# Weight loads that wait for the third x tile, and five weights in 40 pieces

## What was changed

The weight loads on GpSimd wait until the third x tile is in. The fifth x tile is issued before the bias. The first four stores of x plus bias are issued by SyncE, each with a semaphore of its own. On VectorE some of the statistics' last steps (nmr_of) and the copies xf change places. The other five weights load in 40 pieces of one eighth each, one with each of groups 8 to 47, where they loaded whole with groups 8, 12, 16, 20 and 24.

```diff
--- before.py
+++ after.py
@@ -137,6 +137,7 @@
     dW = {n: sem("dW_" + n) for n in ("wq", "wo", "wr", "wkf", "wvf")}
     dWk, dWv = [sem("dWk%d" % i) for i in range(4)], [sem("dWv%d" % i) for i in range(4)]
     dX = [sem("dX%d" % i) for i in range(NX)]
+    dYS = [sem("dYS%d" % i) for i in range(FIRST)]
     dYB = [sem("dYB%d" % i) for i in range(NX)]
     dXN = [sem("dXN%d" % i) for i in range(2)]
     dY = [sem("dY%d" % i) for i in range(2)]
@@ -163,15 +164,27 @@
     def bank_v(gg):
         return {1: 4}.get(gg, 2)
 
+
+    def stored_one(e, gg):
+        if gg < FIRST:
+            e.wait_ge(dYS[gg], 16)
+        else:
+            e.wait_ge(dYB[gg % NX], 16 * ((gg - FIRST) // NX + 1))
+
     def stored(e, total):
-        for i in range(NX):
-            e.wait_ge(dYB[i], 16 * ((total - i + NX - 1) // NX))
+        for gg in range(total - NX, total):
+            stored_one(e, gg)
 
 
     def sync_prog(e):
+        def store_base(gg):
+            e.wait_ge(gXB, gg + 1)
+            e.dma_start(y_h[gg // NG, (gg % NG) * 128:(gg % NG + 1) * 128, :], x_tm[gg % NX]
+                        ).then_inc(dYS[gg], 16)
+
         def load_x(gg):
             if gg >= NX:
-                e.wait_ge(dYB[gg % NX], 16 * (gg // NX))
+                stored_one(e, gg - NX)
             e.dma_start(x_tm[gg % NX], x_h[gg // NG, (gg % NG) * 128:(gg % NG + 1) * 128, :]
                         ).then_inc(dX[gg % NX], 16)
 
@@ -180,11 +193,14 @@
         load_x(1)
         load_x(2)
         load_x(3)
+        load_x(4)
         e.dma_start(bo_bc, bo_h.to_broadcast([128, C])).then_inc(dC, 16)
-        load_x(4)
         e.dma_start(mur_sb, mur_h).then_inc(dMU, 16)
         e.dma_start(muk_sb, muk_h).then_inc(dMU, 16)
+        store_base(0)
         for gg in range(5, NGG):
+            if gg - 4 < FIRST:
+                store_base(gg - 4)
             load_x(gg)
         for ti in range(NTILE):
             q = ti % 2
@@ -287,7 +303,7 @@
                 m = 2 * (gg - NG - 2)
                 if m == 0:
                     e.wait_ge(vKM, 1)
-                    e.wait_ge(dW["wo"], 16)
+                    e.wait_ge(dW["wo"], 128)
                 else:
                     e.wait_ge(aM, m)
                 fold(m, 6)
@@ -349,7 +365,7 @@
             e.wait_ge(dXF[q], 16 * (ti // 2 + 1))
             if ti == 0:
                 for n in ("wq", "wr", "wkf", "wvf"):
-                    e.wait_ge(dW[n], 16)
+                    e.wait_ge(dW[n], 128)
             for j in range(8):
                 b = bank(ti, "q", j)
                 for c in range(NCH):
@@ -456,20 +472,20 @@
         sums(1)
         aggr(1)
         nmr_of(0)
+        nmr_of(1)
         sums(2)
         aggr(2)
-        nmr_of(1)
         xf(0)
+        nmr_of(2)
         sums(3)
         aggr(3)
-        nmr_of(2)
         xf(1)
         nmr_of(3)
         sums(4)
         aggr(4)
         xf(2)
+        nmr_of(4)
         xf(3)
-        nmr_of(4)
         for gg in range(2):
             for h in range(2):
                 kfeat(gg, h)
@@ -754,6 +770,7 @@
 
 
     def gps_prog(e):
+        e.wait_ge(dX[2], 16)
         for n, done in (("wk", dWk), ("wv", dWv)):
             for i in range(4):
                 e.dma_start(WT[n][:, 2 * i:2 * i + 2, :], w_h[n][:, 2 * i:2 * i + 2, :]).then_inc(done[i], 16)
@@ -772,17 +789,18 @@
         for gg in range(NGG):
             e.wait_ge(aXN, gg + 1)
             e.tensor_tensor(x_tm[gg % NX], x_tm[gg % NX], bo_bc, ALU.add).then_inc(gXB, 1)
-            e.wait_ge(gXB, gg + 1)
-            e.dma_start(y_h[gg // NG, (gg % NG) * 128:(gg % NG + 1) * 128, :], x_tm[gg % NX]
-                        ).then_inc(dYB[gg % NX], 16)
+            if gg >= FIRST:
+                e.wait_ge(gXB, gg + 1)
+                e.dma_start(y_h[gg // NG, (gg % NG) * 128:(gg % NG + 1) * 128, :], x_tm[gg % NX]
+                            ).then_inc(dYB[gg % NX], 16)
             if gg > 0:
                 add_k(gg - 1)
             if gg % 4 == 3:
                 e.wait_ge(vXF, gg + 1)
                 e.dma_start(xnT_h[gg // 4], XF[(gg // 4) % 2][:, :, 16:528]).then_inc(dXN[(gg // 4) % 2], 16)
-            if gg in (8, 12, 16, 20, 24):
-                n = ("wo", "wq", "wkf", "wr", "wvf")[gg // 4 - 2]
-                e.dma_start(WT[n], w_h[n]).then_inc(dW[n], 16)
+            if 8 <= gg < 48:
+                n, c = ("wo", "wq", "wkf", "wr", "wvf")[(gg - 8) // 8], gg % 8
+                e.dma_start(WT[n][:, c, :], w_h[n][:, c, :]).then_inc(dW[n], 16)
         add_k(NGG - 1)
         stored(e, NGG)
         for gg in range(NGG):
```

## What the kernel has to compute

```python
xn = layernorm(x)
# attention, 16 heads of 64, with qf = elu(xn @ wq.T) + 1, kf = elu(xn @ wk.T) + 1, v = xn @ wv.T
k_sum = sum(kf, over tokens);  kv = einsum('bhsd,bhse->bhde', kf, v)
attn = (einsum('bhsd,bhde->bhse', qf, kv) / (sum(qf * k_sum) + 1e-6)) @ wo.T + bo
# feed-forward: x_prev is xn shifted by one token
xr = mu_r * xn + (1 - mu_r) * x_prev;  xk = mu_k * xn + (1 - mu_k) * x_prev
ffn = sigmoid(xr @ W_r.T) * (square(relu(xk @ W_k.T)) @ W_v.T)
y = x + attn + ffn
```

## Baseline

| | before |
|---|---|
| time, median of 3 runs | 1773.64 us (1711.19 to 1792.97) |
| profiled execution: time | 1709.18 us |
| profiled execution: span of the slowest core | 1707.6 us |
| spans of the 8 cores | 1701.6 to 1707.6 us |
| TensorE (PE) busy | 1656.5 us, 97% |
| VectorE (DVE) busy | 966.4 us, 57% |
| ScalarE (ACT) busy | 762.6 us, 45% |
| GpSimd (POOL) busy | 394.7 us, 23% |
| transfers by software queue (GpSimd) | 98.58 MB |
| transfers by hardware queue (SyncE) | 50.90 MB |

### Its profile

The page is one execution under the profiler, slowest core; times in us unless marked ns, Lnnn a source line. Parts: engine busy times, 40 slices in busy tenths (PEclk is TensorE's granted clock), DMA queues, the critical chain, the costliest instruction groups (busy, mean ns, idle before and its releaser), DMA issues.

```text
span 1707.6 us, 26122 instructions; the slowest of 8 cores (1701.6 to 1707.6 us)
## 1 busy us (share of the span) xinstructions
PE 1656.5 (97%) x8384; PEld 780.4 (46%) x8384; DVE 966.4 (57%) x1658; ACT 762.6 (45%) x1265; POOL 394.7 (23%) x289
## 2 busy tenths in 40 slices
PE   3999999999999899999999999989999999999997
PEld 1455555555554344444444444434444444444443
DVE  3556566656565655555555645565565555646552
ACT  2455545555554434516345163433615436254360
POOL 2667665766673000000000000000000000000000
PEclk9999999999999899999999999999999999999999
DMA  9579894444442031231321313212131221312113
GB/s 197 173 206 225 229 263 164 155 178 161 161 167 105 25 50 43 33 62 38 50 48 28 62 38 50 50 25 50 26 74 38 38 50 26 74 38 38 26 26 50
DMA packets 51221, 151.15 MB, mean 89 GB/s; under 512 B 4240, under 2 KB 20624, under 8 KB 50448
## 3 DMA queue, kind: packets, MB, share of 16 engines
q0 software_dynamic: 24656, 98.58, 25.5%
q1 hardware_dynamic: 26432, 50.90, 9.7%
HBM read 80.26 MB, written 83.89 MB: 96 GB/s over the span
## 4 chain that ended last, share of the span: by engine, by line
PE 94%; DVE 2%; DMA 2%; issue 1%; ACT 1%; SPq 0%; DVEq 0%; POOL 0%; ACTq 0%; POOLq 0%
PE B L390 39%; PE B L213 25%; PE B L371 12%; PE B L356 12%; DMA x_tm<-x 2%; PE B L229 2%; PE B L206 2%; PE B L332 2%; PE B L221 1%; DVE diff L532 0%; DVE qm L587 0%; DVE M L569 0%; PE B L242 0%; DVE xk L545 0%; DVE k_act L580 0%
## 5 line engine op out<-in xcount | busy, mean ns | idle before, releaser
L790 POOL DMA_DIRECT2D y<-yt x64 | 54.3, 849 | 1104.1 <-DVE yt L628 1043.0
L752 ACT ACTIVATE rl<-B 128x512 f32<-128x512 f32 x128 | 76.3, 597 | 442.2 <-PE B L390 440.2
L390 PE MATMUL B<-WT_wr,xr 128*128 128x512 bf16 x1024 | 242.6, 380 | 3.5 <-DVE xr L539 3.5
L390 PE MATMUL B<-WT_wvf,k_act 128*128 128x512 bf16 x1024 | 242.7, 380 | 0.2 <-issue 0.2
L390 PE MATMUL B<-M,qm 128*128 128x512 bf16 x1024 | 239.3, 379 | 0.0
L371 PE MATMUL B<-xk,WT_wkf 128*128 128x512 bf16 x1024 | 236.8, 382 | 1.7 <-DVE xk L545 1.7
L356 PE MATMUL B<-XF,WT_wq 128*128 128x512 bf16 x1024 | 227.2, 379 | 0.0
L618 DVE SCALAR_TENSOR_TENSOR u<-rl,B 128x512 f32<-128x512 f32 x128 | 88.0, 687 | 245.2 <-PE B L390 219.3
L213 PE MATMUL B<-WT_wv,XF 128*128 128x512 bf16 x992 | 224.2, 379 | 1.3 <-DVE v_tm L452 1.3
L213 PE MATMUL B<-WT_wk,XF 128*128 128x512 bf16 x992 | 224.2, 379 | 0.0
L770 POOL TENSOR_TENSOR ks<-ks,kf_tm 128x1024 f32<-128x1024 f32 x62 | 131.5, 2121 | 118.8 <-DVE kf_tm L447 118.6
(11 more groups left out here) (65 smaller groups left out, 1722.5 us busy)
## 6 DMA issues: line engine op xcount, KB each, us to landing
x_tm<-x SPq DMA_DIRECT2D x64, 512.0 KB, 3.8
y<-x_tm POOLq DMA_DIRECT2D x64, 512.0 KB, 3.7
y<-yt POOLq DMA_DIRECT2D x64, 512.0 KB, 5.3
xnt<-XF POOLq DMA_DIRECT2D x16, 1024.0 KB, 6.6
XF<-xnt SPq DMA_DIRECT2D x16, 1024.0 KB, 5.5
WT_wk<-wk POOLq DMA_DIRECT2D x4, 512.0 KB, 16.1
WT_wv<-wv POOLq DMA_DIRECT2D x4, 512.0 KB, 31.8
WT_wo<-wo POOLq DMA_DIRECT2D x1, 2048.0 KB, 17.0
```

The source lines that it names most:

```text
L390: m = e.matmul(b[:, :], src[:, c, lo:lo + 128], w[:, c, h * 512:(h + 1) * 512], start=(c == 0), stop=(c == NCH - 1))
L752: e.activation(th[j % 2], PS[(NU * ti + AT[("r", j)]) % NR][:, :], AF.Tanh, scale=0.5).then_inc(aTH, 1)
L790: e.dma_start(y_h[gg // NG, (gg % NG) * 128:(gg % NG + 1) * 128, :], yt[gg % 2], accum_op=ALU.add).then_inc(dY[gg % 2], 16)
```

## A guess before measuring

TensorE was taken to set the pace, starving only at the start. A fifth group 15 us earlier at best, counted as 10 us after waits, plus 0 us for the 40 pieces, took 1709.2 to about 1699 us, range 1692 to 1710.

## On the chip

About level: a run takes 0.23% less time than it did.

The changed kernel took 1707.57 us (median of 18 runs), the kernel before 1711.87 us beside it: a ratio of 0.9977, with a 95% interval of 0.9969 to 0.9985. That is faster by 0.2%, about 4 us, where 10 us were forecast. In a second comparison the ratio was 0.9984 (0.9975 to 0.9993).

A forecast was written before the change was run, and what follows sets the result against it.

The forecast's parts named there:

- an earlier start of TensorE: Start of the kernel: TensorE starves there; wk matmuls start near 15 us instead of 24.25, with 10 us gained overall.
- only the start can gain: Whole kernel: TensorE is always busy between 300 and 400 us, so the change can win only at the start.
- the 40 pieces cost nothing: Later weight loads: the 40 pieces spread traffic over a stretch where TensorE waits for nothing, 0 us.
- an earlier start of wk: Start: wk matmuls begin near 15 us instead of 24.25, then follow the pieces of wk.
- the stores' way round the weights' queue: Start: the first four tiles are stored without the weights' queue; no size of its own.
- The step that failed: Start: last wv lands near 41 us whatever the order; fifth group at 52 us at best, 15 us earlier.
- about 11 us of work behind it: Start, TensorE: about 11 us of work follow the last wv before the fifth group.
- the waits that it counted: Start, TensorE: waits for wk pieces and half-speed matmuls reduce the gain from 15 us at best to 10 us.
- The sum of 14 transfers: Start: 14 transfers of 524,288 bytes are 7.34 MB, at 186 GB/s 39 us.
- The strongest rival: Start: held-back wk arrives last, TensorE warms later, first four groups lose 5 us: 1715 us; no chance of its own.

## Looking back

### Why the direction was right and the size was not

Forecast were 1699 us, 10 us less than before, by an earlier start of TensorE. Measured was a ratio of 0.9977 and, in a second comparison, 0.9984: 3 to 4 us less. The time, 1707.57 us, lies inside the range that was stated (1692 to 1710), the gain is less than half of the forecast one.

**What sets the outcome.** The main cause: TensorE came to its wv products only 2.9 us earlier than before (44.0 us against 46.9, means of the eight cores). Its wk products began 5.7 us earlier, but then it waited 8.3 us for pieces of wk, where it had waited for none. And half of the 2.9 us was lost again behind wv, so the fifth group, with which the gapless stretch begins, moved from 63.9 to 62.5 us.

That second loss lies on VectorE. It takes the statistics of the sixth and seventh x tile before it copies the first v out of PSUM, in a fixed order; TensorE can't go on with v until those copies are made. Before the change this order cost next to nothing: on five of the eight cores VectorE was done with the seventh tile and waited for TensorE, and 17.0 us passed from the start of wv to the fifth group. In the changed kernel the seventh tile's statistics came only 0.8 us earlier (50.9 against 51.7), seven cores copied v right behind them, and the same stretch took 18.5 us.

The runs show that taking away the first loss alone only makes the second grow. With the first stores held back until wk was in, wv started 4.3 us earlier than in the changed kernel, but the stretch behind it grew to 23.8 us and the time did not fall (ratio 0.9995); with VectorE's statistics then also placed between the copies of v, the stretch took 17.0 us again, the fifth group started at 56.7 us and the kernel took 1700.73 us against 1709.04 us before (ratio 0.9955). On the changed kernel alone the new order of the copies was not tried; from 18.5 less 17.0 us I estimate it at 1.5 us there. The Trainium skill, page "PSUM — Partial Sum Buffer", section "Engine vs sequencer instructions", says that VectorE's queue is strictly first in, first out; the trace agrees: VectorE stood idle for 8.49 us on the sixth tile, with copies of v behind it, in the kernel before with only the weights held.

**Right: only the start can gain, and the 40 pieces cost nothing.** From the fifth group to the end a core takes 1640.5 us before and 1640.6 us changed. Between 300 and 400 us the DMA share rose from 0.46 to 0.75, and TensorE stayed busy for all 100 us.

**Right as a mechanism, wrong in size: an earlier start of wk.** The forecast was "near 15 us"; in the mean of the cores it was 19.2 us (24.9 before), and 7.3 to 10.0 us of waits for pieces of wk followed on each core. The pieces landed 4.4 us apart; with the first stores held until wk was in, 3.1 us apart. The prediction counted the stores' way round the weights' queue as a gain only. In truth the first two stores, issued between 17.6 and 20.3 us, ran beside the very weights TensorE was waiting for. The last matmuls on pieces of wk so ended only 2.6 us earlier (37.4 to 34.8 us); with the stores held back they ended 7.3 us earlier (30.1).

**The step that failed.** The prediction let the fifth group follow the last piece of wv: it was to land near 41 us "whatever the order", with about 11 us of work behind it, 52 us at best and 57 us with the waits that it counted. Two things in this step are wrong. The landing is mis-sized: in the changed kernel the last piece of wv landed at 48.8 us (mean of the cores; 40.8 before). With the weights held in the kernel before and nothing else changed, it stayed at 40.8 us; with the early stores of the changed kernel held back until wk was in, it came at 45.0 us. So the stores alone are worth at least 3.8 of the 8 us. The sum of 14 transfers had left them out, with the x tiles behind them; both now came ahead of the last wv. By the prediction's own sum the best case was thus near 60 us, not 52. And the path is wrong: TensorE waited for no piece of wv in the changed kernel, late as it was, but for pieces of wk (7.3 to 10.0 us per core) and then for copies of v (1.3 to 3.4 us per core) that stood behind the seventh tile. The 11 us of work hold: with the stores late and the copies of v moved ahead, TensorE took the last piece of wv at 45.42 us on the slowest core and opened the fifth group at 56.57 us.

**Wrong by omission: what the gain consists of.** The prediction gave its parts no shares. The hold on the weights, first in its list, is not shown to gain: without it the changed kernel had its fifth group at 62.1 us (62.5 and 61.5 with it), and added alone to the kernel before, it made that kernel slower (ratio 1.0012), with the fifth group at 65.7 us. Issuing the fifth x tile ahead of the bias gains by itself: the fifth group came at 62.3 us, since the copy of the third tile into XF stands behind the fifth tile's statistics, and these came at 26.6 us in place of 32.6 on the cores shown. Its time ratio, 0.9991 (0.9981 to 1.0001), does not by itself clear 1, but the mean span of the eight cores, over all executions of that comparison, fell by 1.0 ± 0.5 us, where the whole change beside it brought 2.5 ± 0.5 us. What the other 1.6 us belong to, no run tells apart. That the direction came out as forecast is thus in part luck: the hold by itself goes the other way, and the place of the bias, which gains by itself, had been given no share.

**The other side.** The strongest rival, 1715 us because wk arrives last, did not come about; but its outcome showed in small where the hold stood alone (1.0012), by another route: wk was used up 7.5 us earlier, and the copies of v waited longer for the sixth and seventh tile.

**Still open.** The new order of the copies without the late stores was not tried, nor were the early stores and the reordered statistics of the change each alone. Why the seventh tile comes near 51 us in all kernels is read from the traces, not from a run of its own. In the kernel before its load was issued after 42.2 us, behind first stores that shared the weights' queue. In the changed kernel it was issued at 42.51 us, although the store that frees its buffer, issued at 20.0 us, had landed 12.8 us later: in SyncE's order the third store stands ahead of it, and that store waits for GpSimd, which adds the bias to the third tile behind a sum that needs the products of wk:

```profile
38.66 1.04 POOL L784 CAST ks<-kf_tm 128x1024 f32<-128x1024 bf16 x1 [18.81 <-DVE kf_tm L463]
```

With the later stores the load was issued at 43.4 us, when the second store had landed. The seventh load ahead of the third store was not tried.

### What to carry to other kernels

When an engine starves at the start, follow its data to the end of the stretch and list every instruction that another engine has in order ahead of the one that releases it: an earlier start is worth nothing past the first of these that waits for a late transfer. Move work on late data behind work on data that is there, and do it together with moving the transfers: here the transfers alone brought nothing clear, and both together 8 us. Look at the order in a queue of transfers too: a load behind a store waits for all that the store waits for. And put no store beside a load that the busiest engine is waiting for, from whichever engine it is issued.

### What the runs showed of the hardware

A weight piece is counted in the profile by the 512 KB that it writes, in bfloat16, though it reads twice that. The DMA queues of the changed kernel's slowest core, 20 to 45 us (packets, MB, share of the 16 engines; the first is GpSimd's, the second SyncE's):

```profile
q0 software_dynamic: 843, 3.06, 82.8%
q1 hardware_dynamic: 432, 1.57, 18.7%
```

GpSimd's queue wrote 3.06 MB in 82.8% of 25 us, about 148 GB/s when it has the engines; SyncE's moved 1.57 MB in 18.7%, about 336 GB/s. So a casting transfer of the same counted size took over twice the time of a plain one. By these rates I estimate 38 us for the 14 first transfers, close to the 39 us that the prediction took for them; a store or x tile more takes about 1.6 us each, and in the changed kernel four stores and two x tiles were issued before the last piece of wv had landed at 48.7 us.
